# Last expert layer: slots ahead of the last chunk's projection, rows loaded in batches, first-layer weights kept in SBUF and addressed from a TensorE register

### What does this kernel compute?

```python
x = x + y @ wo.T                                   # attention output, projected
flat = _rmsnorm(x, ln2_w).reshape(-1, Cx)
probs = jax.nn.softmax(flat @ router_w.T, axis=-1)
tp, ti = jax.lax.top_k(probs, TOPK)                # 2 of 8 experts per row
tp = tp / (jnp.sum(tp, axis=-1, keepdims=True) + 1e-09)
weights = jnp.sum(tp[..., None] * jax.nn.one_hot(ti, NE, dtype=flat.dtype), axis=1)
for e in range(NE):                                # HID is 341
    hh = jax.nn.silu(flat @ w1[e].T) * (flat @ w3[e].T)
    out = out + weights[:, e:e + 1] * (hh @ w2[e].T)
```

### What does the change do?

The first-layer weights of all eight experts are loaded to SBUF before the slots, and each of the 18 first-layer matmuls takes its weights at an address computed from a register that TensorE loads once per slot. The rows of the slots are loaded in eight batches (of 2, 13, 7, 1, 2, 5, 8 and 8 slots) and not one by one. A slot's row carries its destination and its router weight, so DVE no longer computes destinations, and the weight is applied where ACT copies the slot's output. The two copies of a row are stored apart (first_rows, second_rows). Slot 0 comes ahead of the last chunk's division and projection; these run among slots 0 to 2, the division as four transposes of the denominators, a reciprocal of one column per head, and four matmuls with the identity. The second-layer weights are split in place and no longer pass through DRAM.

```diff
-        w2 = A16[:, 6:6 + E1, 4 * CW:4 * CW + W2C]
-        o = 5376 + W13
...
+        w2 = A16[:, 6:6 + E1, 2 * CW:2 * CW + W2C]
+        w13 = [A16[:, 6:6 + E1, o:o + 2 * H1] for o in (0, 4 * CW)]
...
+        BATCHES = [(0, 2, G_flat), (2, 15, G_flat[:, 2 * RW:]), (15, 22, A[:, 4, 2 * CW:]), (22, 23, R[:, ROWS_AT:]),
+                   (23, 25, A[:, 5, 2 * CW:]), (25, 30, A[:, 5, 2 * CW + 2 * RW:]), (30, 38, R[:, ROWS_AT + RW:]),
+                   (38, 46, R[:, ROWS_AT + 9 * RW:])]
...
+        STEPS_AT = {7: (0, 2), 8: (2, 8), 9: (8, 14), 10: (14, CHOSEN), 11: (CHOSEN, CHOSEN + 6), 12: (CHOSEN + 6, PLACED)}
...
+            def load_batch(b):
+
+                n0, n1, home = BATCHES[b]
+                if b % NB == 0:
+                    sp.wait_ge(s_in[b // NB], 16 * 2 * GT)
+                if b >= NB:
+                    sp.wait_ge(s_sT, BATCHES[b - NB][1])
+                sp.dma_start(home[:, 0:RW * (n1 - n0)].rearrange("p (s w) -> p s w", w=RW),
+                             slots_in[P * n0:P * n1, :].rearrange("(s p) w -> p s w", p=P)).then_inc(s_xr[b % NB], 16)
 
...
-            for n in range(4):
-                load_first(n)
-            for n in range(3):
-                load_rows(n)
-            for k in range(SLOTS):
-                new_group = (k + 3) % GS == 0
-                if k + 3 < SLOTS and not new_group:
-                    load_rows(k + 3)
-                if k + 4 < SLOTS:
-                    load_first(k + 4)
-                if k + 3 < SLOTS and new_group:
-                    load_rows(k + 3)
-                if k == PAIRS_AT - 4:
-                    load_pairs(0)
-                if k == PAIRS_AT + 6:
-                    store(0)
-                    store(1)
+            for e in range(E1):
+                for part in range(2):
+                    sp.dma_start(w13[part][:, e, :], w_split[e, :, 2 * H1 * part:2 * H1 * part + 2 * H1]).then_inc(s_w13l, 16)
+            sp.wait_ge(s_negT, NC)
+            sp.wait_ge(s_od, NC - 1)
+            for b in range(2 * NB):
+                load_batch(b)
+            sp.wait_ge(s_h3, PAIRS_AT - 5)
...
-                pool.wait_ge(s_dst, n + 1)
                 pool.indirect_dma_start(out=slots_out[:, :],
-                                        out_offset=bass.IndirectOffsetOnAxis(ap=dest[g][:, n % GS:n % GS + 1], axis=0),
+                                        out_offset=bass.IndirectOffsetOnAxis(ap=slot_rows(n)[:, D + 1:D + 2].bitcast(I32), axis=0),
                                         in_=slot_out(n), in_offset=None,
...
-                act.activation(slot_out(n), ps[:, Y_BANK + n % 2, 0:P], ACT.Copy, scale=1.0 / (SH * SW)).then_inc(s_yc, 1)
-
...
+                elif what[0] == "dt":
+                    pe.wait_ge(s_od, NC)
+                    for q in range(TPC):
+                        last = pe.transpose(ps[:, bank, P * q:P * q + P], d_sb[NC - 1][:, P * q:P * q + P], ident[:, :])
+                elif what[0] == "db":
+                    for q in range(TPC):
+                        last = pe.matmul(ps[:, bank, P * q:P * q + P], inverse_rows[:, P * q:P * q + P],
+                                         ident[:, :], start=True, stop=True)
...
+                elif what[0] == "dt":
+                    chain(dve.reciprocal(inverse, ps[:, bank, :].rearrange("p (q h d) -> p q h d", q=TPC, h=NH)[:, :, :, 0]))
+                    dve.tensor_copy(inverse_rows.rearrange("p (q h d) -> p q h d", q=TPC, h=NH),
+                                    inverse.unsqueeze(3).broadcast_to([P, TPC, NH, HD])).then_inc(s_rmf, 1)
+                elif what[0] == "db":
...
+            def chosen(n):
+
+                g = n // GS
+                if n % GS == 0:
+                    pe.wait_ge(s_route, (g + 1) * ROUTE_STEPS)
+                expert[n] = pe.value_load(expert_i[g][0:1, n % GS:n % GS + 1], min_val=0, max_val=E1 - 1)
...
-                pe.wait_ge(s_w13l[n % 4], AGAIN + 16 * (n // 4 + 1))
+                if n == 0:
+                    pe.wait_ge(s_w13l, AGAIN + 16 * 2 * E1)
+                chosen(n)
...
-                            w = r if part and m else P
-                            o = 2 * H1 * part + H1 * m + k0
-                            last = pe.matmul(ps[0:w, bank + n % 2, P * k:P * k + P], w13[n % 4][:, o:o + w], a,
+                            w = r if m else P
+                            o = H1 * m + k0
+                            last = pe.matmul(ps[0:w, bank + n % 2, P * k:P * k + P], w13[part][:, bass.ds(expert[n], 1), o:o + w].rearrange("p a d -> p (a d)"), a,
...
-            unit(("out", NC - 1))
             slot_transpose(0)
             for k in range(SLOTS + 2):
                 if k + 1 < SLOTS:
                     slot_transpose(k + 1)
+                if k == 7:
+                    pe.wait_ge(s_rmf, unit_no[("tr", NC - 1)] + 1)
+                    unit(("logit", NC - 1))
+                if k == 11:
+                    unit(("rank", 1))
                 if k < SLOTS:
                     hidden1(k)
+                if k == 0:
+                    unit(("dt", NC - 1))
+                if k == 1:
+                    unit(("db", NC - 1))
+                if k == 2:
+                    unit(("out", NC - 1))
+                if k == 5:
+                    unit(("tr", NC - 1))
                 if k >= 2:
                     output1(k - 2)
-                if k == 2:
-                    unit(("tr", NC - 1))
-                if k == 4:
-                    pe.wait_ge(s_rmf, unit_no[("tr", NC - 1)] + 1)
-                    unit(("logit", NC - 1))
-                if k == 9:
-                    unit(("rank", 1))
...
-            def destinations(n):
-
-                g, k, src = n // GS, n % GS, x32[n % 3]
-                dve.wait_ge(s_xr[n % 3], AGAIN + 16 * (n // 3 + 1))
-                chain(dve.scalar_tensor_tensor(out=dest_f[g][:, k:k + 1], in0=src[:, D + 1:D + 2], scalar=row_no[:, n:n + 1],
-                                               in1=src[:, D:D + 1], op0=ALU.is_equal, op1=ALU.add))
-                dve.scalar_tensor_tensor(out=dest[g][:, k:k + 1], in0=src[:, D + 2:D + 3], scalar=row_no[:, n:n + 1],
-                                         in1=dest_f[g][:, k:k + 1], op0=ALU.mult, op1=ALU.add).then_inc(s_dst, 1)
 
...
-            divide(NC - 1)
-            unit(("out", NC - 1))
```

More of the change, by code:

```diff
@@ L39 @@
 SLOTS = GROUPS * GS
-RW = D + 4
+RW = D + 2
 W13 = 4 * H1
@@ L206, in program @@
         rope = slot(0, 6, 6)
[L207 to L210, removed]
+        yT = A[:, 0, :].rearrange("p (c t) -> p c t", c=NC)
+        r_sb = A[:, 14, 3 * CW:4 * CW]
+        o_sb = [A[:, 1, CW * c:CW * c + CW] for c in range(NC)]
+        d_sb = [A[:, j, CW * c:CW * c + CW] for c, j in ((1, 14), (1, 15), (0, 14), (3, 15))]
+        squares = A[:, 14, 0:CW].rearrange("p (t d) -> p t d", t=TPC)
         Pb = slot(3, 6, 8).rearrange("p (b h) t -> p b h t", b=2)
@@ new lines, in program, with row_of @@
+        w13 = [A16[:, 6:6 + E1, o:o + 2 * H1] for o in (0, 4 * CW)]
+        first_rows = R[:, 0:NT * RW].rearrange("p (t w) -> p t w", w=RW)
+        second_rows = R[:, NT * RW:2 * NT * RW].rearrange("p (t w) -> p t w", w=RW)
+        ROWS_AT = 2 * NT * RW + 10 * NT * 8
+        def row_of(which, t):
+            return (second_rows if which else first_rows)[:, t, :]
+        G_flat = G[:, :, :].rearrange("p t d -> p (t d)")
+        BATCHES = [(0, 2, G_flat), (2, 15, G_flat[:, 2 * RW:]), (15, 22, A[:, 4, 2 * CW:]), (22, 23, R[:, ROWS_AT:]),
+                   (23, 25, A[:, 5, 2 * CW:]), (25, 30, A[:, 5, 2 * CW + 2 * RW:]), (30, 38, R[:, ROWS_AT + RW:]),
+                   (38, 46, R[:, ROWS_AT + 9 * RW:])]
@@ new lines, in program, with slot_rows @@
+        NB = len(BATCHES) // 2
+        assert BATCHES[-1][1] == SLOTS and ROWS_AT + 17 * RW <= 4 * T
+        batch_of = {n: b for b, (n0, n1, _) in enumerate(BATCHES) for n in range(n0, n1)}
+        def slot_rows(n):
+            n0, _, home = BATCHES[batch_of[n]]
+            return home[:, RW * (n - n0):RW * (n - n0) + RW]
+        silu_sb = [A[:, 6 + n, 3 * CW:3 * CW + 3 * P] for n in range(2)]
+        g32 = [A[:, 8 + n, 3 * CW:3 * CW + 3 * P] for n in range(2)]
+        g16 = [A16[:, 10 + n // 2, 6 * CW + CW * (n % 2):6 * CW + CW * (n % 2) + 3 * P] for n in range(6)]
@@ L256, in slot_out @@
+        x16 = [A16[:, 13, 6 * CW + P * n:6 * CW + P * n + P] for n in range(4)]
         def slot_out(n):
@@ L281, in program @@
         slot_no = R[0:1, o + 200:o + 200 + GS]
[L282 to L285, removed]
+        empty_end = R[:, o + 224:o + 224 + 2 * SLOTS].rearrange("p (s w) -> p s w", w=2)
+        empty_row = R[:, o + 316:o + 316 + D]
+        expert_cmp = R[0:1, o + 444:o + 444 + GS * E1]
+        assert o + 444 + GS * E1 <= 5 * T
         xT16 = xT[:, :].bitcast(F16)
         xT16 = xT[:, :].bitcast(F16)
-        lg1 = R[:, 2 * T:2 * T + 10 * NT * 8].rearrange("p (n t e) -> p n t e", n=10, e=8)
```

(153 more changed lines are left out.)

82 lines of the change are left out of this document (34 added, 48 removed).

### What does the profiler show before the change?

The page is one execution under the profiler, slowest core; times in us unless marked ns, Lnnn a source line. Parts: engine busy times, 40 slices in busy tenths (PEclk is TensorE's granted clock), DMA queues, the critical chain, the costliest instruction groups (busy, mean ns, idle before and its releaser), DMA issues.

```text
span 667.6 us, 12510 instructions
## 1 busy us (share of the span) xinstructions
PE 531.4 (80%) x4013; PEld 301.6 (45%) x4013; DVE 456.3 (68%) x1146; ACT 321.3 (48%) x547; POOL 265.7 (40%) x288
## 2 busy tenths in 40 slices
PE   2999958799998999876758879989876772688780
PEld 2533324577775545432222233242225661578670
DVE  6898756889999355766918949963507870466582
ACT  0788948669992011105435535456443640345350
POOL 3000014133562122323648979920542347444351
PEclk9999976899998999866758979989975995689895
DMA  8999850001000501166523300030311752477753
GB/s 311 391 422 423 353 209 29 1 19 33 24 8 22 118 0 36 36 156 158 151 78 93 107 33 1 1 95 1 118 46 53 197 157 78 125 197 213 219 158 106
DMA packets 48856, 83.07 MB, mean 124 GB/s; under 512 B 8592, under 2 KB 36288, under 8 KB 44448
## 3 DMA queue, kind: packets, MB, share of 16 engines
q1 hardware_dynamic: 44848, 76.96, 35.9%
q0 software_dynamic: 2496, 5.18, 2.2%
q10 hardware_dynamic: 1456, 0.22, 0.2%
HBM read 66.25 MB, written 13.70 MB: 120 GB/s over the span
## 4 chain that ended last, share of the span: by engine, by line
PE 39%; issue 16%; DVE 9%; POOL 7%; DMA 5%; ACT 4%; SPq 2%; another core or an unknown queue 1%; DVEq 0%; POOLq 0%; ACTq 0%
PE ps L1402 7%; PE ps L1666 6%; PE ps L1330 5%; PE ps L1313 5%; DMA R<-slots_in 3%; PE ps L1568 3%; POOL G L881 3%; PE ps L1688 3%; DVE A L2121 2%; PE ps L1560 2%; PE ps L1479 2%; ACT A L1134 2%; PE ps L1650 1%; POOL A L862 1%; POOL A L861 1%
## 5 line engine op out<-in xcount | busy, mean ns | idle before, releaser
L2121 DVE TENSOR_REDUCE A<-ps 128x1 f32<-128x512 f32 (+3 forms) x160 | 86.0, 602 | 13.3 <-PE ps L1479 12.2
L1134 ACT ACTIVATE A<-ps 128x1024 f32<-128x1024 f32 (+3 forms) x80 | 67.5, 892 | 41.3 <-PE ps L1560 40.6
L881 POOL TENSOR_TENSOR G<-G,A 128x1024 f32<-128x1024 f32 (+3 forms) x40 | 74.0, 1876 | 14.4 <-ACT A L1134 13.0
L926 POOL DMA_INDIRECT slots_out<-A x46 | 49.2, 1069 | 65.0 <-DVE A L2256 41.8
L1666 PE MATMUL ps<-R 128*128 128x128 f16 (+1 forms) x828 | 64.0, 236 | 12.2 <-issue 12.2
L1666 PEld LDWEIGHTS ps<-R 128*128 128x128 f16 (+1 forms) x828 | 57.7, 108 | 14.5 <-issue 13.8
L1402 PE MATMUL ps<-A,G 128*128 128x512 f32 x128 | 60.8, 607 | 0.0
L1236 PE MATMUL ps<-R,G 128*128 128x512 f32 x128 | 59.2, 605 | 1.1 <-DVE G L1762 0.8
L1479 PE MATMUL ps<-A 96*128 96x512 f16 (+3 forms) x160 | 51.7, 387 | 6.3 <-DVE A L2121 3.8
L1330 PE MATMUL ps<-R 128*128 128x128 f16 x768 | 49.7, 223 | 6.4 <-DVE x L1882 4.2
L1330 PEld LDWEIGHTS ps<-R 128*128 128x128 f16 x768 | 46.7, 100 | 14.0 <-issue 4.9
(11 more groups left out here) (257 smaller groups left out, 999.7 us busy)
## 6 DMA issues: line engine op xcount, KB each, us to landing
A<-in_adj_t SPq DMA_DIRECT2D x16, 1024.0 KB, 17.5
R<-w_split SPq DMA_DIRECT2D x46, 341.0 KB
R<-in_adj_in SPq DMA_DIRECT2D x7, 1024.0 KB, 8.4
xn<-in_adj_in SPq DMA_DIRECT2D x5, 1024.0 KB, 12.9
xT<-in_adj_in SPq DMA_DIRECT2D x4, 1024.0 KB, 12.6
slots_in<-R SPq DMA_DIRECT2D x1, 3036.0 KB, 15.0
R<-slots_in SPq DMA_DIRECT2D x46, 66.0 KB
A<-in_f_w SPq DMA_DIRECT2D x16, 170.5 KB
```

The source lines that it names most:

```text
L881: pool.tensor_tensor(total, total, probabilities(n, pair)[:, :, t0:CW], ALU.add).then_inc(s_sum, 1)
L926: pool.indirect_dma_start(out=slots_out[:, :], out_offset=bass.IndirectOffsetOnAxis(ap=dest[g][:, n % GS:n % GS + 1], axis=0), in_=slot_ou ...
L1134: act.activation(probabilities(n, pair)[:, :, t0:CW], ps[:, 2 * pair:2 * pair + 2, t0:CW], ACT.Exp, scale=1.0 / (SQ * SQ * float(HD) ** 0. ...
L2121: dve.reduce_max(pm[:, h, t % TPC, b:b + 1], ps[:, bank, 0:width], AX_X).then_inc(s_rmf, 1)
```

### How fast was the old version?

| | us |
|---|---|
| median of 3 executions | 667.93 (666.0 to 668.13) |
| the profiled execution's own time | 669.65 |
| its span in the trace | 667.6 |
| PE busy | 531.4 (80%) |
| DVE busy | 456.3 (68%) |
| ACT busy | 321.3 (48%) |
| POOL busy | 265.7 (40%) |

### What did the forecast say?

It took PE, the stall during scattering, then PE at low rate with DMA and queue waits as bounds. 668 - 38 (33 + 9 - 4) + 20 gave 650 us, plus a few for dearer addresses: 653 us, range 637 to 676.

### Did it help?

Run time went up by 3.7%.

The kernel after takes 691.95 us (median of 10, 688.38 to 695.05) against 668.03 us before; the ratio is 1.0367, 95% interval 1.0333 to 1.04. It is slower by 24 us where 15 us less was forecast. The profiled executions have spans of 667.6 and 688.7 us.

What follows compares the result with a forecast made beforehand.

Steps and rivals of the forecast that it cites:

- The price of an address: In the slots' 18 first-layer matmuls: 80 ns each with a register address against 56 ns fixed, 20 us added over 46 slots.
- Its way to a slower kernel: Addressed matmuls cost some 110 ns, 828 add 45 us, the stall grows a few us: near 678 us; chance of slower 0.20.
- Waits removed: From 575.8 to 647 us, waits for slot-row DMA, SyncE's queue and issuing of loads go: about 33 us less.
- The earlier start: Before the first slot, whose matmuls began at 509.70 us: slots can start some 9 us earlier.
- the division and projection put among them: Division and projection, moved among the slots, give 4 us back, as an estimate.
- The stall: From 547 to 575 us, while the second group's rows are scattered: 28 us with no cause in what is removed, left unchanged.

### Why was the prediction wrong?

**Main cause.** The change lets TensorE compute, in every slot, 12 addresses for the weights of its first layer, and each such instruction holds its instruction stream for 0.12 us. With the first layer's weights read at a fixed address (one expert's weights for every slot), and nothing else altered, the kernel took 647.06 us and not 691.95; with the address instructions for half of these matmuls 670.26 us; and with each slot's own weights loaded to a fixed place again, so that the whole computation is done, 649.52 us. The slot took 1.95, 2.65 and 3.37 us with 6, 12 and 18 address instructions, of which 6 are the second layer's, as before. Little else held the slots up in the kernel after: TensorE had its full clock (0.98 of 2.4 GHz granted) and waited 3.1 us for DVE and ACT in the 99.5 us of slots behind the stall (the 24 to 28 us in which the second group's rows are scattered), and the DMA had a share of 0.15. Of the 43.4 us by which the spans with and without the 12 instructions differ (688.7 and 645.3), 40.2 lie in the slots behind the stall (99.5 and 59.3 us).

**The price of an address, the step that failed.** The prediction took 80 ns for a matmul with an address from a register and 56 ns for one without, 24 ns more, and from that 20 us. The term measured 45 us. The 80 ns came from nine matmuls that stand behind 18 with fixed addresses. While the array works through those 18, the instruction stream gets ahead, and part of the address instructions costs nothing: with the first layer at a fixed address and the register loaded ahead of it, the same nine, with the same 6 address instructions, took 0.51 us, 56 ns each. The prediction said that its term was a lower bound for this reason, and then added only a few us. Its way to a slower kernel, 110 ns per matmul and 45 us added, had the mechanism and, for the added time, the size; it was taken for the unlikely case. That the size fits is in part luck: a first-layer matmul took 92 ns (18 in 1.66 us), while the slot as a whole grew by 1.42 us, and not every slot counted in full, as 46 times 1.42 would be 65 us. The unit was wrong as well: the cost hangs on the instructions that compute addresses and not on the matmuls. Where the addresses were computed once and kept in registers, 18 matmuls with register addresses took 1.00 us, 56 ns each, as with fixed ones. The Trainium skill, page "TensorE: Matmul & The Clock Gate", section "Wait — 56ns, not 53.3ns?", says that matmuls and weight loads are issued straight to the engine, and that matmuls back to back start 55.6 ns apart at 128 columns and 2.4 GHz. The trace agrees with the distance, 56 ns, also for addresses that lie in registers.

**The duration shown is not the cost.** The trace shows an address instruction with 46 ns, while 6 more of them lengthen a slot by 0.70 to 0.72 us, 0.12 us each, and the 12 of one slot's first layer start 0.13 us apart (11 steps in 1.4 us). The Trainium skill, page "Perfetto Trace Analysis", section "Sequencer-only Instruction (DRAIN, etc)", says that for an instruction which the sequencer handles alone the profile shows the execution only, and that fetch, decode and the pushing of semaphores lie outside. By that rule 12 of them cost more than 0.55 us a slot; the trace agrees, since 12 more cost 1.42 us. How the rest of the 0.12 us is made up was not measured.

**Waits removed, sized too high.** The prediction took 33 us of DMA waits and queue time from the shares of the chain of waits. With fixed addresses and all other parts of the change, the slots behind the stall took 59.3 us and not 71.2, 12 us less. A wait on that chain need not be idle time of TensorE: while a load is awaited, earlier slots can still be computed. The view of waits has the right size: in this stretch of the kernel before, PE stood idle for row loads 9.5 us in 7 waits (engine, line, what was waited for, us in total, times, longest):

```profile
PE ps L1650 <- DMA R<-slots_in: 9.5, 7, 2.7
```

Busy time says the same, and the prediction quoted it: 60.47 of 71.20 us, so 10.7 us to be had at the same work. What is more, with no address computed and no register loaded at all the kernel took 646.25 us, and ACT and DVE held a slot at about 2.1 us; the kernel before did a slot in 1.9 us between its waits, for example from 612.86 to 614.73 us:

```profile
612.86 1.01 PE ps L1666 x18
...
614.73 1.02 PE ps L1666 x18
```

**The earlier start was right, but not all of it counts.** Slot 0's matmuls began at 498.70 and not at 509.70 us, 11 us earlier where 9 were forecast. With fixed addresses the stall ended 7 us earlier than before, at 568.6 and not 575.8 us, as the first group's slots took 43.1 us where they had taken 37.1: 6 us given back where 4 were forecast for the division and projection put among them. What part of the 6 us these two have was not measured. In the kernel after they took 47.0 us, and only 4 of the 11 were left.

**The stall was left alone rightly.** While GpSimd scatters the second group's rows, TensorE issues about two matmuls per us. This lasted 28 us before, 26 us after, and 26.5 us with fixed addresses. More instructions did not lengthen it.

**The sum.** Forecast were -38 and +20 us. Measured are -23 us (from before to the kernel without the first layer's address instructions, 669.69 to 647.06 in one comparison) and +45 us (647.06 to 691.95). Of the 22.3 us between these two kernels' spans, 7.2 lie ahead of the stall's end, 11.9 in the slots behind it and 3.2 in what follows them, which the prediction did not count. Both terms missed in the same direction.

### What carries over to other kernels?

Before weights or rows are addressed by a register, count the instructions that compute addresses per round and price them by what a round grows with more of them, not by the duration shown, nor by a place where fixed instructions run ahead of them. An address that was computed once and kept in a register cost nothing here; where the set of values is small, or the loads can be had behind other work (here 341 KB a slot for 2.5 us), fixed addresses on the engine that binds are the better choice. And take what a removed wait can give from the idle time of the engine that binds; the chain's share was more here, 23 us for row loads where TensorE stood idle 9.5 us for them.

### What did the runs show that was not expected?

- One address instruction costs TensorE's instruction stream 0.12 us, alike from 6 to 12 and from 12 to 18 a slot, where 46 ns are shown. Below 6 a slot nothing more was gained (646.25 us with none), as ACT and DVE then set the pace.
- The load of a register on TensorE, 302 ns and 0.47 us with what follows, costs 4 to 6 us over 46 slots if the stream has slack, and perhaps nothing, as the two intervals overlap (650.9 us with it and 646.70 us without); with 18 address instructions a slot it is in the open, within the 0.6 us ahead of each slot.
- The stall, 24 us to 28 us long, in which TensorE issues one or two matmuls and then pauses, mostly for 0.4 to 1.2 us, stands in the kernel before, in the one after and in all six others, always while GpSimd scatters the second group's rows. What causes it stays open; no run here tried it.
